# Where the sync engine issues the DMA transposes of an attention pair

**Trace summary.** One profiled execution on the slowest core, in us unless ns is written; L12 is line 12 of the kernel. 1 busy time (PEld: TensorE's weight loads), 2 busy tenths in 40 slices (PEclk: granted clock), 3 DMA queues, 4 the chain that ended last, 5 costly groups with the idle time before them and its releaser, 6 DMA issues.

```text
span 330.9 us, 5094 instructions
## 1 busy us (share of the span) xinstructions
PE 291.9 (88%) x1578; PEld 248.8 (75%) x1578; DVE 176.4 (53%) x434; ACT 162.6 (49%) x304; POOL 146.9 (44%) x130
## 2 busy tenths in 40 slices
PE   6999999999999999999829696896979495998991
PEld 6999999999999888899707575392859364384880
DVE  4889866666666522616336282625546272701065
ACT  4953333333333442219537584846659375851123
POOL 2002446464655455596622718072464527094100
PEclk9999999999999999999969999796999989699998
DMA  7877753646533794513290917356290909172013
GB/s 276 313 266 260 218 187 129 190 127 182 193 119 130 269 343 136 150 51 129 71 200 0 234 38 183 86 129 140 71 198 12 255 3 208 63 163 45 0 43 149
DMA packets 51918, 49.27 MB, mean 149 GB/s; under 512 B 41056, under 2 KB 41920, under 8 KB 51776
## 3 DMA queue, kind: packets, MB, share of 16 engines
q1 hardware_dynamic: 49792, 47.63, 49.6%
q0 software_dynamic: 1680, 0.62, 1.0%
q10 hardware_dynamic: 432, 0.85, 0.7%
HBM read 37.44 MB, written 2.21 MB: 120 GB/s over the span
## 4 chain that ended last, share of the span: by engine, by line
SPq 12%; DVE 9%; DMA 8%; PE 7%; POOL 6%; ACT 5%; issue 5%; DVEq 0%; POOLq 0%; ACTq 0%
DMA scratch<-shared 8%; SPq L298 7%; POOL w_lo L352 5%; SPq L302 5%; DVE shared L830 4%; PE bank L925 4%; PE bank L1018 3%; ACT shared L526 2%; ACT scratch L538 2%; DVE stats L890 1%; DVE res L889 1%; DVE shared L810 1%; SPq L248 1%; ACT h_hi L443 1%; DVE row_inv L819 0%
## 5 line engine op out<-in xcount | busy, mean ns | idle before, releaser
L389 POOL DMA_INDIRECT mask_cells<-scratch x48 | 56.4, 1175 | 72.9 <-DMA mask_cells<-scratch 30.0
L352 POOL TENSOR_TENSOR w_lo<-w_raw,w_hi 128x1024 fp32r<-128x1024 f32 x18 | 43.1, 2398 | 70.8 <-DVE shared L830 69.2
L1018 PE MATMUL bank<-scratch,vp 128*128 128x384 f16 (+1 forms) x144 | 39.6, 410 | 28.2 <-DMA scratch<-shared 28.2
L443 ACT ACTIVATE w_hi<-w_raw 128x1024 fp32r<-128x1024 f32 x49 | 51.5, 1053 | 21.2 <-PE bank L925 19.6
L916 PE MATMUL bank<-x_hi,w_hi 128*128 128x384 f32 x176 | 58.8, 334 | 0.0
L917 PE MATMUL bank<-x_lo,w_hi 128*128 128x384 f32 x176 | 58.8, 334 | 0.0
L918 PE MATMUL bank<-x_hi,w_lo 128*128 128x384 f32 x176 | 58.8, 334 | 0.0
L1018 PEld LDWEIGHTS bank<-scratch,vp 128*128 128x128 bf16 (+1 forms) x144 | 11.7, 114 | 55.8 <-issue 54.8
L810 DVE CUSTOM_DVE_ANT_0 shared<-bank,mask 128x384 f32<-128x384 f32 x48 | 24.8, 555 | 52.7 <-DMA scratch<-shared 48.1
L526 ACT ACTIVATE shared<-shared,neg_max 128x384 f32<-128x384 f32 x48 | 29.0, 604 | 37.0 <-DVE neg_max L810 37.0
L641 DVE TENSOR_TENSOR w_lo<-w_raw,w_hi 128x1024 fp32r<-128x1024 f32 x31 | 37.8, 1223 | 16.2 <-ACT w_hi L443 15.2
(11 more groups left out here) (100 smaller groups left out, 462.9 us busy)
## 6 DMA issues: line engine op xcount, KB each, us to landing
w_raw<-weights SPq DMA_DIRECT2D x53, 512.0 KB
shared<-key_rows SPq DMA_DIRECT2D x6, 512.0 KB
shared<-start SPq DMA_DIRECT2D x5, 320.0 KB, 7.0
res<-x_rows SPq DMA_DIRECT2D x1, 1536.0 KB, 6.9
out<-res SPq DMA_DIRECT2D x6, 256.0 KB, 2.0
mask_cells<-scratch POOLq DMA_INDIRECT x48
shared<-start ACTq DMA_DIRECT2D x2, 320.0 KB, 6.2
mask_cells<-mask SPq DMA_DIRECT2D x1, 576.0 KB, 4.9
```

Source lines behind the costliest of these rows:

```text
L352: nc.gpsimd.tensor_tensor(lo, w_raw[:, s, cols], hi.bitcast(F32), ALU.subtract)\
L389: nc.gpsimd.indirect_dma_start(out=mask_cells, out_offset=bass.IndirectOffsetOnAxis(ap=cell[:, c:c + 1], axis=0), in_=cell_value[:, c:c + ...
L443: nc.scalar.activation(w_part(t, s, slice(0, F))[0], w_raw[:, s, :], ACT.Copy).then_inc(w_hi_done, 1)
L1018: return pe.matmul(out_bank[h][0:cols.stop - cols.start, 0:N].rearrange("p (b q) -> p b q", b=NT), vp[:, par, m, h, cols], turned[:, h, :, ...
```

**Starting point.**

| what | before |
|---|---|
| time, median of 3 runs | 332.25 us (331.42 to 334.98) |
| time of the profiled execution | 332.98 us |
| its span | 330.9 us |
| TensorE busy, share of the span | 291.9 us, 88% |
| ScalarE, VectorE, GpSimd busy | 162.6, 176.4, 146.9 us |
| idle time of TensorE ahead of the values product (L1018), all pairs, put down to the transposes | 28.2 us |
| share of the chain of waits: transposes in flight / SP issuing L298 / GpSimd L352 / SP issuing L302 | 8.2% / 6.9% / 5.1% / 4.5% |
| mean granted TensorE clock | 0.955 |

**Reference program.**

```python
q = x @ wq.T + bq
k = x @ wk.T + bk
v = x @ wv.T + bv
q2 = (q @ wiq.T + biq).reshape(N, H, D).transpose(1, 0, 2)
k2 = (k @ wik.T + bik).reshape(N, H, D).transpose(1, 0, 2)
v2 = (v @ wiv.T + biv).reshape(N, H, D).transpose(1, 0, 2)
...
scores = jnp.einsum('hnd,hmd->hnm', q2, k2) * scale + mask[None]
attn = jax.nn.softmax(scores, axis=-1)
out = jnp.einsum('hnm,hmd->hnd', attn, v2)
out = out.transpose(1, 0, 2).reshape(N, OUT_F)
return out @ wo.T + bo
...
x = _layernorm(x + _L0_gnn_ref(...), axis=-1)
```

**Change tried.** In SP's loop over the tiles, the transposes of pair a stand behind the load of tile 41 + 2a; now they stand behind the load of tile 40 + 2a, and the load of tile 41 + 2a comes after them.

```diff
             for t in range(2 * RING, TILES):
                 load_tile(t, t % RING)
...
-                a, odd = divmod(t - PAIR_TILE - 2 * RING - 1, 2)
+                a, odd = divmod(t - PAIR_TILE - 2 * RING, 2)
                 if a >= 0 and not odd:
                     for h in range(2):
                         turn(a, h)
```

**Predicted.** The prediction took an engine loop to bound the kernel before and TensorE after, at 14.8 us a pair; 22 us from six periods, 5 from the first pair and 2 from the last sum to 29, taken as 27: 305 us, range 299 to 313.

**Outcome.** The edit saved 11.6% of the run time.

| what | before | after |
|---|---|---|
| time, median of 4 runs | 332.91 us (331.42 to 334.98) | 294.49 us (293.62 to 294.98) |
| ratio after to before | | 0.884, 95% interval 0.878 to 0.889 |
| span of the profiled execution | 330.9 us | 292.4 us |
| TensorE busy | 291.9 us, 88% | 281.9 us, 96% |
| first values product starts at | 171.60 us | 164.65 us |

The kernel is 38.4 us faster. All of it lies in the attention stage: the first values product comes 7.0 us earlier and the seven periods behind it are 31.6 us shorter together. The output stage is as long as before.

The account below looks back on a forecast made before the run.

Parts of the forecast that it names:

- a loop over engines and not TensorE: Attention stage, kernel before: an engine loop sets the pair's 18.5 us, while TensorE is busy only 14.03 at clock 1.00.
- 2.4 us of GpSimd and 0.33 of SP leave the loop: Attention loop: GpSimd's low part (2.41), SP's weight-tile issue (0.33) and hand-overs of some 0.2 come off, about 2.9 us.
- the first transposes also start earlier: Attention loop: the first transpose can start when the first head's planes are there; about 4.6 us from landing to start.
- TensorE's 14.0 us a pair would bind: Attention stage after the change: TensorE's 14.0 us a pair sets the time, with ScalarE's 12.04 busy close behind.
- imperfect hand-overs: Attention pair: an allowance on top of TensorE's 14.0 us, making the forecast 14.8 a pair.
- The six periods to the seventh values product: Attention stage, between landings of the first and seventh pair: 6 x 3.6 = 22 us given back.
- ScalarE's in-order mix: Attention stage: ScalarE's ordered exponentials, evacuations and splits may hold back a few us, taking the 29 us sum to 27.
- The first pair: Start of attention: its transposes land some 5 us earlier, as TensorE was busy only 11.34 of 18.5 there.
- The last period: End of attention, where TensorE fills more of the time with the output projection: gives 2 us.
- the clock as a help: TensorE's clock may help: the values product after 4.47 us idle took 5.29; no gain was sized.
- The loop of the other engines: Attention loop after the change: about 4.6 + 8.4 = 13.0 us a pair, against 18.5 before.
- The way to the other side: Second weight tile reaches ScalarE late, splits stall, each step lengthens half a microsecond: 336 us; chance of slower 0.02.

**Why the prediction was right in direction and short by 10.5 us.**

The main cause of the 38.4 us is a wait that the transposes inherited from their neighbour in SP's queue. The load of the second weight tile waits for a low part on GpSimd, which itself starts only after the pair's last low plane; all that stands behind that load waits too. With the transposes behind the first tile's load but still made to wait for the same GpSimd low part, the kernel took 324.75 us; made to wait for the last low plane alone, 303.09 us; with no added wait, 294.49 us. From the 332.49 us that the kernel before took beside these runs down to 294.49, 7.7 us are the load's place itself (to 324.75, a single run), 21.7 the wait for GpSimd's low part, and 8.6 the transposes of the first head going out before the last plane is there.

Point by point:

- That a loop over engines and not TensorE set the pair's time was right. The kernel before took 18.3 to 18.7 us a pair whether its mean granted clock in that period was 0.84 or 1.00.
- That 2.4 us of GpSimd and 0.33 of SP leave the loop was right: with the load moved behind the transposes but the wait for GpSimd kept, a pair took 17.2 us, and with GpSimd's low part out of the loop as well 14.65. That the first transposes also start earlier was right too, and is the last 8.6 us.
- That TensorE's 14.0 us a pair would bind after the change was right: 13.93 us busy of 13.93, and the transposes land 2.5 us before they are read.
- **The step that failed is the margin put on top of that bound.** The prediction raised TensorE's 14.0 us to 14.8 a pair for "imperfect hand-overs". The six periods to the seventh values product took (247.13 - 164.65) / 6 = 13.75 us against 18.40 before, and gave 27.9 us, not 22. Five of them took 13.94 us each; the sixth, in which TensorE has fewer matmuls (74 recorded, against 85), took 12.79, and the prediction had priced it like the others, which is 2.0 us of the miss. The further 2 us held back for ScalarE's in-order mix were not lost either: 29 us of sum was called the best case, and the kernel gained 38.4. ScalarE was busy 11.70 us of 13.93 and TensorE never waited for it in the steady steps. The other hand-overs lie beside TensorE's queue and have slack, so they add nothing to its period. These two terms are 8 of the 11.4 us by which the forecast gain of 27 was too small.
- The first pair was sized at 5 us; its values product came 6.95 us earlier. TensorE had stood idle for 7.01 us ahead of it, and 0.54 were left.
- The last period was sized at 2 us and gave 18.35 - 14.64 = 3.7. TensorE looked busy there for 17.16 us of 18.35, but at a granted clock of 0.85; the same 67 matmuls took 14.64 us at 1.00. The prediction named the clock as a help and gave it no number. The clock matters in the full periods too: where its mean was 0.84 to 0.91, the same 84 or 85 matmuls kept TensorE busy for 15.5 to 16.7 us in the kernel before, and 13.93 is its time at 1.00.
- The loop of the other engines was priced at 13.0 us with 8.4 for the four transposes, counted from a landing at 208.40; that is the start of the values product, and the landing was at 208.26. Behind no weight tile the transposes took 7.5 us, so the loop had more room under TensorE's 14 us than forecast. This alone does not move the time, since TensorE binds.
- The way to the other side, a second weight tile that reaches ScalarE late and lengthens every step, did not come: in the step looked at, that load is issued at 215.98, 1.3 us after the low part that it waits for is done (214.67), and TensorE shows no idle time for it.

Of the clock: in the kernel before, a values product behind 4.47 us of idle TensorE took 5.29 us and one behind 1.69 us took 3.76; in the kernel after, the first waits 0.54 us and the others not at all, and each takes 3.76 or 3.77. The mean granted clock was 0.84 to 1.00 by period before and 1.00 after. Of the eight values products before, the five behind the longest waits (3.04 to 7.01 us) took 5.2 to 6.4 us and three took 3.76. The length of the wait alone does not sort them: with the load moved but the wait for GpSimd kept, one behind only 1.91 us took 5.29, at a granted clock of 0.68. The Trainium skill, page "TensorE: Matmul & The Clock Gate", section "HAM oscillation — how this bites in real kernels", tells of a loop whose waits for DMA send the clock back down at every turn; the trace agrees in part, with the numbers above: behind five of eight waits, and not at every turn. Before the change the periods were as long at the lower clock as at 1.00, since the loop set their length.

**What to carry to other kernels.**

An issuing queue hands every wait of one DMA to all that stand behind it: for each transfer on the critical loop, ask what its neighbour ahead waits for, and follow that wait through the other engines. Where a loop is taken below the work of the busiest engine, forecast that engine's own time for the period without a margin for hand-overs that lie beside its queue, and read its busy time together with the granted clock: here 13.93 us came with a clock of 1.00, once the waits were gone. A wait that seems needless may keep two engines apart: here it was better to let the transposes pass GpSimd's wait for the last low plane (294.49 us) than to take that wait away and leave SP's order as it was (301.39 us).

**What the runs showed of the hardware that was not expected.**

GpSimd's 2.4 us subtraction and VectorE's operations on two inputs in SBUF did not run side by side. With GpSimd's wait for the last low plane taken away, VectorE's product of 128 x 3 elements, 0.16 us on average in the kernel before, took 2.34 us in one step, ending as GpSimd's operation ended, and 0.61 on average over 16; a low plane took 0.84 instead of 0.62. In the kernel after, two VectorE operations with one input in PSUM (L797) took 1.13 us together in the middle of a GpSimd low part, 0.56 each as elsewhere. The Trainium skill, page "SBUF — State Buffer", section "Who interferes with whom", says that a VectorE instruction with two SBUF inputs contends with a GpSimd instruction that reads SBUF, and that the port pair they share is an exclusive lock; the trace agrees, with these numbers.

A weight load of 512 KB issued 0.1 us ahead of the four transposes made them take 8.4 us from first issue to landing, where they took 7.5 with that load moved behind them and the wait for GpSimd kept, and the issue of one of them 2.35 us instead of 1.3. Which part of the way holds it is open.
